# The dt product of a Mamba-2 layer moves 4 columns in place of 128

### What is the reference?

```python
zxbcdt = x @ in_proj_w                      # 128 -> 644 columns
z   = zxbcdt[..., :D_INNER]                 # 256
xBC = zxbcdt[..., D_INNER:D_INNER + CONV_DIM]  # 384
dt  = zxbcdt[..., D_INNER + CONV_DIM:]      # 4
...
dt = jax.nn.softplus(dt + dt_bias)
decay = jnp.exp(dt * A)
dtx = dt[..., None] * xh
```

### What does the change do?

The dt product moves columns 640 to 643 of the input projection, which are dt, in place of columns 516 to 643, of which it used the last four. The four results of a unit (one for each 124 tokens) lie side by side in 16 PSUM columns, not 128 columns apart, and VectorE reads them from there. Number and order of the instructions stay.

```diff
                     for j in range(4):
                         t0 = PADL + CH * (j % 2)
 
-                        last = product(psum[0:CH, 1, 128 * j:128 * j + 128],
+                        last = product(psum[0:CH, 1, NH * j:NH * j + NH],
                                        [v[:, j // 2, t0:t0 + CH] for v in hnT2[b % 2]],
-                                       [v[:, 516:644] for v in w_in2], True, True)
+                                       [v[:, 640:644] for v in w_in2], True, True)
                     last.then_inc(S.pd_ready, 1)
...
                 def dt_first(b):
                     dve.wait_ge(S.pd_ready, b + 1)
                     ins = V.tensor_tensor(uu.rearrange("p (j h) -> p j h", h=NH),
-                                          psum[0:CH, 1, :].rearrange("p (j n) -> p j n", n=128)
-                                          [:, :, 124:128],
+                                          psum[0:CH, 1, 0:4 * NH].rearrange("p (j h) -> p j h", h=NH),
                                           dtb[:, :].unsqueeze(1).broadcast_to([CH, 4, NH]), ALU.add)
```

### What did one profiled run look like?

The page is one execution under the profiler, slowest core; times in us unless marked ns, Lnnn a source line. Parts: engine busy times, 40 slices in busy tenths (PEclk is TensorE's granted clock), DMA queues, the critical chain, the costliest instruction groups (busy, mean ns, idle before and its releaser), DMA issues.

```text
span 982.5 us, 22369 instructions
## 1 busy us (share of the span) xinstructions
PE 889.5 (91%) x6324; PEld 778.4 (79%) x6325; DVE 728.4 (74%) x2099; ACT 500.9 (51%) x1259; POOL 590.7 (60%) x649
## 2 busy tenths in 40 slices
PE   4897999999999999999877489999999999489998
PEld 3676877878778788778765389999999999478887
DVE  4467799888898888988887456565665556599993
ACT  3333555555655555555432245555555555466563
POOL 5435555777777777777755775454545545365561
PEclk9979999999999999999997689999999999889999
DMA  7500000101001100000047523322222222223332
GB/s 186 94 12 12 1 12 12 33 25 30 18 27 32 31 25 17 28 22 22 11 120 219 150 60 85 89 81 69 65 62 60 60 62 68 69 87 101 113 86 53
DMA packets 72056, 59.12 MB, mean 60 GB/s; under 512 B 19168, under 2 KB 61467, under 8 KB 71984
## 3 DMA queue, kind: packets, MB, share of 16 engines
q1 hardware_dynamic: 63440, 41.88, 16.7%
q0 software_dynamic: 8544, 16.34, 5.0%
HBM read 35.62 MB, written 23.81 MB: 60 GB/s over the span
## 4 chain that ended last, share of the span: by engine, by line
PE 46%; DVE 25%; issue 15%; POOL 10%; DMA 2%; ACT 1%; SPq 0%; DVEq 0%; POOLq 0%; ACTq 0%
PE psum L972 13%; PE psum L957 13%; DVE arena L1509 5%; DVE arena L1861 4%; POOL x_slots L1367 4%; PE psum L650 3%; PE psum L651 3%; PE psum L652 3%; DVE arena L1866 2%; DVE h_all L1557 2%; PE psum L805 2%; POOL arena L1343 2%; PE psum L966 2%; DVE arena L1517 2%; PE psum L788 2%
## 5 line engine op out<-in xcount | busy, mean ns | idle before, releaser
L1194 ACT ACTIVATE arena<-psum,arena 128x128 f32<-128x128 f32 x556 | 158.9, 368 | 126.5 <-PE psum L957 126.5
L1400 POOL DMA_INDIRECT y_tokens<-arena x139 | 139.6, 1004 | 127.4 <-DVE arena L1811 94.4
L957 PE MATMUL psum<-arena 128*128 128x128 f32 x1112 | 150.1, 279 | 6.0 <-DVE arena L1804 3.3
L972 PE MATMUL psum<-arena 128*128 x1112 | 154.4, 282 | 0.4 <-DVE arena L1811 0.4
L1367 POOL DMA_INDIRECT x_slots<-arena,idx x128 | 128.4, 1003 | 34.5 <-issue 34.5
L957 PEld LDWEIGHTS psum<-arena 128*128 128x128 f32 x1112 | 137.8, 195 | 7.0 <-issue 4.0
L972 PEld LDWEIGHTS psum<-arena 128*128 128x128 f32 x1112 | 136.5, 193 | 5.7 <-issue 0.6
L1798 DVE COPY arena<-arena 128x644 f32 x139 | 78.2, 563 | 73.0 <-issue 57.3
L1804 DVE TENSOR_SCALAR arena<-psum,lng,lnb 128x128 f32<-128x128 f32 x139 | 57.0, 410 | 41.1 <-PE psum L966 40.5
L1509 DVE TENSOR_TENSOR_SCAN arena<-psum,arena 124x496 f32<-124x496 f32 x64 | 72.6, 1175 | 5.4 <-PE psum L788 5.4
L1337 POOL TENSOR_TENSOR arena<-arena 128x496 f32<-128x496 f32 x32 | 40.0, 1251 | 33.5 <-DVE arena L1537 33.5
(11 more groups left out here) (283 smaller groups left out, 2202.0 us busy)
## 6 DMA issues: line engine op xcount, KB each, us to landing
arena<-x_slots SPq DMA_DIRECT2D x139, 64.5 KB
arena<-y_tokens SPq DMA_DIRECT2D x16, 448.0 KB
arena<-in_x SPq DMA_DIRECT2D x16, 256.0 KB, 3.1
out_tokens<-arena SPq DMA_DIRECT2D x16, 224.0 KB
y_tokens<-arena POOLq DMA_INDIRECT x139
x_slots<-zero_src SPq DMA_DIRECT2D x33, 64.5 KB, 4.6
moe_all<-in_x SPq DMA_DIRECT2D x4, 512.0 KB, 5.8
x_slots<-arena,idx POOLq DMA_INDIRECT x128, 2.5
```

The costliest lines, as they stand in the source:

```text
L957: last = nc.tensor.matmul(psum[:, 2 + b.q % 2, k * 128:(k + 1) * 128], w1_blk[b.q % 4][:, k * 128:(k + 1) * 128], hT[b.q % 2], start=True, ...
L972: last = nc.tensor.matmul(psum[:, 4 + c.q % 2, 0:F], EHT[c.q % 2][:, k * 128:(k + 1) * 128], w2[:, ds(at + k * F, F)], start=(k == 0), sto ...
L1194: last = nc.scalar.activation(EHT[t.q % 2][:, k * 128:(k + 1) * 128], psum[:, 2 + t.q % 2, k * 128:(k + 1) * 128], ACT.Silu, bias=w1_blk[t ...
L1400: nc.gpsimd.indirect_dma_start(out=y_tokens, out_offset=bass.IndirectOffsetOnAxis(ap=xb[t.q][:, F:F + 1].bitcast(i32), axis=0), in_=YO[t.q ...
```

### How fast was the old version?

| | |
|---|---|
| time, median of 3 runs | 984.83 us (984.4 to 987.14) |
| profiled execution, its own time | 984.23 us |
| its span in the trace | 982.5 us |
| TensorE matmul busy | 889.5 us, 91% |
| TensorE weight load busy (overlaps) | 778.4 us, 79% |
| VectorE busy | 728.4 us, 74% |
| ScalarE busy | 500.9 us, 51% |
| GpSimd busy | 590.7 us, 60% |
| granted TensorE clock, 100 to 480 us | 1.00 |
| granted TensorE clock, 25 to 100 us | 0.91 |

### What happened to the run time?

Run time went up by 0.79%.

The changed kernel takes 995.88 us (median of 15 runs, 990.29 to 1000.03) against 987.20 us (15 runs, 981.99 to 990.39) for the kernel before, measured beside it. The ratio is 1.0079, with a 95% interval of 1.0055 to 1.0103: slower by 0.8%, where 984.2 us, no change, was forecast. The profiled execution of the changed kernel took 991.69 us, with a span of 989.9 us. That is 7.4 us more than the span before, and it is one of the mildest runs: the granted clock, averaged over the execution, was 0.957 in it, and 0.930 to 0.957 in all. The profiled execution of the kernel before is a mild one too, with 0.965, the highest of its 31 runs in the experiments, which have 0.945 to 0.965.

What follows compares the result with a forecast made beforehand. It took VectorE's long scans and dt_first, then TensorE's conv, to bound each unit. Savings of 0.3 us from the add and a small part of 2.6 us, together about 0.6 us, led to 984.2 us, range 981.5 to 987.2 us.

Steps and rivals of the forecast that it cites:

- The load sets the pace, not the moved columns: In the dt product's twelve products: the weight load sets the pace, so narrowing saves 0.16 us a unit, 2.6 us in 16.
- TensorE's wait before the next unit's convolution absorbs the difference: TensorE idles 0.65 us each time before the conv; the 0.16 us saving falls into it, nearly nothing reaching the end.
- The packed results and VectorE's read are worth a few tenths at most: VectorE's add, 0.08 us on the chain, may save a hundredth or two with its operand lying together, 0.3 us in all.
- No term for the clock: The sum held only the add's 0.3 us and a small part of 2.6 us; a lower clock stood outside it.
- the strongest way to the slower side: Lower granted TensorE clock for a unit or two because less is moved, giving 991 us; slower had chance 0.09.
- The size of the other side: Slower case: clock falls as between 25 and 100 us, where about 7 us of full clock were missing, giving 991 us.
- 0.6 us for savings: Whole kernel: 0.3 us from VectorE's add plus a small part of 2.6 us in units where TensorE has no wait.

### Why was the prediction wrong?

The forecast was 984.2 us, no change; the change makes the kernel 0.8% slower, 995.88 against 987.20 us. The cause is the granted TensorE clock. In the profiled execution it falls to half three times between 100 and 480 us, where the kernel works through its units of about 30 us. Each fall begins inside the dt product, which now moves 4 columns, lasts about 6.8 us and lengthens its unit by 2.2 us: 6.5 of the 7.4 us between the two spans.

- **The load sets the pace, not the moved columns: right, but the saving was mis-sized.** The estimate was 0.16 us a unit, from row sums that move one column at 0.099 us a pass. Measured, twelve dt products take 1.32 us with 4 columns, 1.32 us with 64 and 1.35 us with 128, which is 0.11 us each. The saving is 0.03 us a unit, 0.5 us in 16. The Trainium skill, in "TensorE: Matmul & The Clock Gate", section "LDWEIGHTS (loading the stationary operand)", gives a weight load of P columns P / 1.2 ns; for the 124 stationary columns here that would be an estimate of 103 ns, and the measured 0.11 us is close to it.
- **TensorE's wait before the next unit's convolution absorbs the difference: right, up to the size of the wait.** The wait was 0.65 us a unit. It took up not only a saving: with three more matmuls of 0.77 us a unit the wait is gone and the units are as long as before, 29.9 and 30.5 us in turn. But a fall of 6.8 us at half speed takes 3.4 us of full clock; in the unit at 273 us the wait is gone, the whole chain from 268 to 285 us is TensorE's, and 2.2 us reach the end.
- **The packed results and VectorE's read are worth a few tenths at most: too small to be seen.** With the results put 128 columns apart again and 4 columns still moved, the ratio is 1.0077, as slow as with both.
- **No term for the clock: this is the step that failed.** The prediction's sum goes on as if the 1.00 between 100 and 480 us would stay, and nothing is given for that. It named a lower clock as the strongest way to the slower side, and gave slower only 0.09. Measured, the clock over these 380 us is 0.97, with 3 x 3.4 = 10.2 us of full clock missing. Busy time gave no warning: TensorE was 5.90 us busy of 5.90 ahead of the fall at 150.9 us, and 5.89 us in the same stretch of the kernel before, which has no fall there. What had changed was how much it moved: eight row-sum passes of one column and then twelve products of 4, with the decay transposes and the scores between them.
- **The size of the other side.** The prediction priced a lower clock at 7 us of full clock, all of it reaching the end, 991 us. Measured, 2.2 of the 3.4 us of a fall reach the end, but more is missing. Over all executions the granted clock had a mean of 0.957 before (31 runs) and 0.944 after (17 runs). If a fall is half speed, the time at half is twice the missing share of the span, by the unrounded means 84.3 us before and 111.6 us after. That is 27 us more, about four falls of 6.8 us where the profiled execution has three more between 100 and 480 us. At 2.2 us each they would make 9 us, an estimate, and the medians are 8.7 us apart. The remaining 3.0 us between 984.2 and 995.88 us are not the change's: the forecast took off 0.6 us for savings, and it started from three runs of the kernel before with a median of 984.83 us, where fifteen have 987.20 us.

That the clock is the cause and not a companion is shown by three kernels that keep it up between 100 and 480 us. With 64 columns moved, at the same 1.32 us for the twelve products, the ratio was 1.0022 (0.9981 to 1.0063), and the mean clock over the runs 0.955. With 4 columns moved, but the dt product behind the three 496-column products of B and C, it was 1.0012 (0.9968 to 1.0057), and the mean clock 0.957. With three 496-column matmuls put ahead of it, which move as many columns as were taken away, the units are as long as in the kernel before; the whole kernel was at 1.0062 all the same, and in its profiled execution what was lost lies in the start of the pipeline, where the clock stood at half for about 20 us. None of the three profiled executions has a fall that begins between 100 and 480 us; the two with 4 columns in the old place and nothing wide put ahead of them, whatever the packing of the results, have three each. That rests on one profiled execution of each kernel, and the times and mean clocks of all runs bear it out for the first two.

The Trainium skill, in the same page, section "HAM oscillation — how this bites in real kernels", gives idle gaps of TensorE as what takes the clock down. The fall at 80.9 us in the kernel with the three added matmuls, inside a wait of 3.26 us, agrees with it. The three falls of the changed kernel between 100 and 480 us don't: they came with no idle time ahead of them, so here the measurement decides: TensorE was busy throughout, moved little, and lost its clock.

What stays open: not every unit has a fall (3 of 16 in the profiled execution), and what picks the unit was not tried. Neither was a width between 4 and 64, nor whether the three added matmuls bring on the long fall at the pipeline's start.

### What carries over to other kernels?

A matmul whose pace is set by its weight load gets nothing from moving fewer columns: here 4, 64 and 128 columns all took 0.11 us. Before narrowing one, read what stands beside it on TensorE; if the neighbours are narrow too (row sums, transposes, small scores), the useless columns may be what holds the clock, and a narrow product may do better behind a wide one, as it did here. Work that goes into a wait of its engine can be free: 0.77 us a unit cost nothing here where the wait had been 0.65 us on average. When times differ and busy shares don't, read the granted clock by windows, and look at the instruction in which it falls. Do it over the whole kernel: one of these kernels won its clock back in the units and lost it at the start.

### What did the runs show of the hardware?

- The clock fell to half with TensorE 5.90 us busy of the 5.90 us before; what had gone was moved columns, 12 x 124 = 1488 a unit. With 1488 columns put back in wide matmuls, no fall began between 100 and 480 us in the profiled execution.
- A fall lasted about 6.8 us in each of the three cases and ended while the wide products of the same unit ran at half speed, their starts 0.41 us apart, then 0.22 us.
- The clock fell in 3 of 16 units of the profiled execution, and it changes from run to run: executions of the changed kernel had a mean clock between 0.930 and 0.957 and took 990.29 to 1000.03 us.
